# Pair tiles by way of a DRAM table, in place of copies inside SBUF

## What was changed

Each component is written whole to a DRAM table, 16 partitions of 4 x 4 KB, into the row order of the finished pair tile; a read of 128 rows then fills each pair tile. SyncE waits for a group's writes ahead of its reads. In the second half the writes stand ahead of the wait for the corrections of the first. Two waits of SyncE for landed tiles are dropped, and two semaphores of the attention are made one.

```diff
+        y0_tab = dram("y0_tab", (2, 2, 2, 2, R, 2, OB, 2, HALF), F32)
...
+            def pair_tiles(apart):
+
+                return [(bp, e0, e0 ^ apart) for bp in range(2) for e0 in range(2)]
+
             def by_pairs(half):
 
                 sp.wait_ge(y0hi_done, TPH * (half + 1))
                 sp.wait_ge(y0lo_done, TPH * (half + 1))
+                for apart in (1, 0):
+                    for bp, e0, e1 in pair_tiles(apart):
+                        for s, k in enumerate((NPAIR * bp + e0, NPAIR * bp + 2 + e1)):
+                            sp.dma_start(y0_tab[half, bp, e0, e1, :, s].rearrange("r q w t -> q r (w t)"),
+                                         plain[half][OB * k:OB * (k + 1)].bitcast(F32).rearrange("q r w t -> q r (w t)")).then_inc(y0_out[apart], 16)
                 if half:
                     sp.wait_ge(g_mm, HC)
                     sp.wait_ge(u_mm, HC)
                 for apart in (1, 0):
-                    for bp in range(2):
-                        for e0 in range(2):
-                            e1 = e0 ^ apart
-                            for i, k in enumerate((NPAIR * bp + e0, NPAIR * bp + 2 + e1)):
-                                for r in range(R):
-                                    at = OB * (2 * r + i)
-                                    sp.dma_start(by_pair[at:at + OB, bp, e0, e1].bitcast(F32), plain[half][OB * k:OB * (k + 1), r].bitcast(F32)).then_inc(yt_in[apart], 16)
+                    sp.wait_ge(y0_out[apart], 8 * 16 * (half + 1))
+                    for bp, e0, e1 in pair_tiles(apart):
+                        sp.dma_start(by_pair[:, bp, e0, e1].bitcast(F32),
+                                     y0_tab[half, bp, e0, e1].rearrange("r s q w t -> (r s q) w t")).then_inc(yt_in[apart], 16)
 
             by_pairs(0)
-            for of in yt_in:
-                sp.wait_ge(of, 8 * R * 16)
...
-                    for of in yt_in:
-                        sp.wait_ge(of, 2 * 8 * R * 16)
...
-                        pe.wait_ge(yt_in[e[0] ^ e[1]], 8 * R * 16 * (half + 1))
+                        pe.wait_ge(yt_in[e[0] ^ e[1]], 4 * 16 * (half + 1))
```

More of the change, by code:

```diff
@@ L465, in build_adaln_ffn @@
         nets_mm, nets_done = sem("nets_mm"), sem("nets_done")
-        att_max, att_exp, att_done = (sem(s) for s in ("att_max", "att_exp", "att_done"))
+        att_exp, att_done = sem("att_exp"), sem("att_done")
         attx_mm, attx_done, mix_done = (sem(s) for s in ("attx_mm", "attx_done", "mix_done"))
@@ L473, in build_adaln_ffn @@
         k_mm, k_done = sem("k_mm"), sem("k_done")
-        kara_in = sem("kara_in")
+        kara_in, y0_out = sem("kara_in"), [sem(f"y0_out{apart}") for apart in range(2)]
         yt_in = [sem(f"yt_in{apart}") for apart in range(2)]
@@ L891, in _ @@
             conv_hi(3)
-            act.wait_ge(att_max, 1)
+            act.wait_ge(att_done, 1)
             nc.scalar.activation(att, att_raw[:], ACT.Exp, bias=sm[:, 1:2], accum_out=sm[:, 2:3]).then_inc(att_exp, 1)
@@ L1112, in _ @@
             link(nc.vector.reduce_max(sm[:, 0:1], att_raw[:], axis=AX.X))
-            nc.vector.tensor_scalar(sm[:, 1:2], sm[:, 0:1], -1.0, None, ALU.mult).then_inc(att_max, 1)
+            nc.vector.tensor_scalar(sm[:, 1:2], sm[:, 0:1], -1.0, None, ALU.mult).then_inc(att_done, 1)
             magnitudes(2)
@@ L1582, in first_chunks @@
                 scale(2)
-                pe.wait_ge(att_done, 1)
+                pe.wait_ge(att_done, 2)
                 mm(SCALE_BANK[:, 0:NT * KC], sel[:, 0:P], att_by_tile[:].rearrange("n t k -> n (t k)"), start=True, stop=True).then_inc(attx_mm, 1)
```

## What the kernel has to compute

```python
# x: 32 x 32 x 512
x = x + _L0_ffn_ref(_L0_cond_ref(x, cond_128, conv weights, bias), w_gate, w_up, w_down)
x = x + _L1_ffn_ref(_L1_cond_ref(x, ...), gate_w, expert_w, expert_b)
# _L0_cond: grouped conv1d, 9 taps, 4 groups, + context + bias
# _L0_ffn: octonion linear layers on ternary weights, 512 -> 1366 -> 512
xp = x.reshape(B, T, 8, D // 8)                 # 8 components of 64 features
gate = oct_ternary_linear(xp, w_gate).reshape(B, T, -1)
up = oct_ternary_linear(xp, w_up).reshape(B, T, -1)
h = jax.nn.silu(gate) * up
out = oct_ternary_linear(h.reshape(B, T, 8, -1), w_down).reshape(B, T, D)
# _L1_cond: three small layers, softmax over 8 kernels, mixed 1x1 conv
# _L1_ffn: 32 experts of 512 x 512, the top 2 of each token
```

## The kernel as it stood

| what | value |
|---|---|
| median of three runs | 300.63 us |
| the profiled execution's own time; its span | 302.3 us; 300.3 us |
| TensorE matmul busy | 267.8 us (89%) |
| chain that ended last: SyncE's issues at L629 | 26% of the span |
| chain that ended last: TensorE | 26% |
| `by_pair<-plain` | 128 transfers of 64 KB |
| DMA, mean over the span | 234 GB/s |

### Its profile

The page is one execution under the profiler, slowest core; times in us unless marked ns, Lnnn a source line. Parts: engine busy times, 40 slices in busy tenths (PEclk is TensorE's granted clock), DMA queues, the critical chain, the costliest instruction groups (busy, mean ns, idle before and its releaser), DMA issues.

```text
span 300.3 us, 4921 instructions
## 1 busy us (share of the span) xinstructions
PE 267.8 (89%) x1719; PEld 161.1 (54%) x1719; DVE 141.8 (47%) x394; ACT 84.0 (28%) x146; POOL 88.3 (29%) x93
## 2 busy tenths in 40 slices
PE   7789949929999999997899966999999999998695
PEld 3368526617768777875777735433333433332382
DVE  3475823624653367357391422541447331341596
ACT  2274345605323212365431101221111111113200
POOL 1567960000020000000074612342776354212110
PEclk9979999978999999999999995999999999999999
DMA  7905565649960466566750699992699999996947
GB/s 275 384 0 99 96 104 98 103 75 331 342 246 29 88 104 105 93 104 103 283 210 4 221 385 421 421 387 76 194 364 413 422 417 415 419 414 278 384 190 272
DMA packets 23545, 70.31 MB, mean 234 GB/s; under 512 B 6476, under 2 KB 8300, under 8 KB 19169
## 3 DMA queue, kind: packets, MB, share of 16 engines
q1 hardware_dynamic: 18608, 59.64, 60.8%
q0 software_dynamic: 3472, 7.81, 7.1%
q10 hardware_dynamic: 1440, 2.56, 2.3%
HBM read 54.84 MB, written 13.47 MB: 227 GB/s over the span
## 4 chain that ended last, share of the span: by engine, by line
SPq 33%; PE 26%; DMA 18%; DVE 9%; issue 8%; POOL 4%; ACT 1%; POOLq 0%; DVEq 0%; ACTq 0%
SPq L629 26%; PE bank L1753 10%; SPq L660 5%; DMA wbuf<-in_w 5%; PE bank L1638 4%; DMA y_tab<-yv 4%; PE bank L1803 4%; DVE acc L1413 4%; POOL slots L775 3%; DMA xp_first<-in_xp 2%; PE bank L1438 2%; DMA r_tab<-res,recs 2%; DMA slots<-kept,sid 2%; DVE acc L1418 2%; DMA by_pair<-plain 2%
## 5 line engine op out<-in xcount | busy, mean ns | idle before, releaser
L1753 PE MATMUL bank<-wbuf,xT 128*32 128x512 f32 (+1 forms) x432 | 74.2, 598 | 3.9 <-DMA wbuf<-in_w 3.9
L1803 PE MATMUL bank<-md,hid 128*128 128x512 f32 x176 | 51.7, 426 | 0.2 <-DVE hid L1138 0.2
L1638 PE MATMUL bank<-by_pair,ty 128*128 128x512 f32 x128 | 33.7, 410 | 12.5 <-DMA by_pair<-plain 12.5
L1753 PEld LDWEIGHTS bank<-wbuf,xT 128*32 128x32 f32 (+1 forms) x432 | 20.2, 122 | 41.4 <-issue 40.4
L775 POOL DMA_INDIRECT slots<-kept,sid x16 | 16.2, 1015 | 83.0 <-DVE sid L1179 79.9
L1803 PEld LDWEIGHTS bank<-md,hid 128*128 128x128 f32 x176 | 31.8, 194 | 9.5 <-issue 4.6
L1215 DVE COPY xT<-bank 128x512 f32<-128x512 f32 x20 | 13.8, 692 | 46.2 <-PE bank L1726 46.1
L1638 PEld LDWEIGHTS bank<-by_pair,ty 128*128 128x128 f32 x128 | 24.6, 196 | 18.9 <-issue 13.8
L1002 ACT ACTIVATE res<-bank,recs 128x512 f32<-128x512 f32 x20 | 13.7, 687 | 73.3 <-PE bank L1753 73.3
L790 POOL DMA_INDIRECT r_tab<-res,recs x17 | 17.2, 1011 | 27.5 <-ACT res L1002 25.3
L1132 DVE TENSOR_TENSOR htmp<-bank,stmp 128x512 f32<-128x512 f32 x22 | 15.1, 691 | 21.4 <-PE bank L1638 13.3
(11 more groups left out here) (207 smaller groups left out, 319.6 us busy)
## 6 DMA issues: line engine op xcount, KB each, us to landing
wbuf<-in_w SPq DMA_DIRECT2D x32, 1024.0 KB, 18.1
by_pair<-plain SPq DMA_DIRECT2D x128, 64.0 KB, 2.4
r_tab<-in_zero SPq DMA_DIRECT2D x1, 4096.0 KB, 24.1
wbuf<-r_tab SPq DMA_DIRECT2D x8, 512.0 KB, 7.5
acc<-in_x SPq DMA_DIRECT2D x1, 2048.0 KB, 9.8
y_tab<-yv SPq DMA_DIRECT2D x8, 256.0 KB, 7.4
out<-acc ACTq DMA_DIRECT2D x8, 256.0 KB, 2.2
base<-in_base SPq DMA_DIRECT2D x3, 352.0 KB, 7.3
```

Of the source, the lines that this page charges most:

```text
L1638: v = mm(RING[u % 3][y_][:], ty[:, a, y_, bp, m], by_pair[:, bp, e[0], e[1], part], start=False, stop=(bp == 1 and part == 1), skip_group_ ...
L1753: v = mm(RS[t % 2][p0:p0 + w], xT[x_slot(t)][:, c, p0:p0 + w], wbuf[buffer(r)][:, c], start=(c == 0), stop=(c == DC - 1))
L1803: v = mm(DN[j % 2][:], hid[:, t, part, c], md[:, c], start=(c == 0 and part == 0), stop=(c == HC - 1 and part == 1))
```

## Forecast, written ahead of the run

TensorE was taken to wait for the pair tiles. Slow writes, then reads, would put it 16 us behind in the first half and about 30 after the second; later stages absorb a few us: 325 us, range 288 to 335.

## Timing with the edit

New time over old: 1.0481, so slower.

The changed kernel took 315.64 us (median; 315.21 to 316.37), the kernel before 300.86 us on the same chip: a ratio of 1.0481, 95% interval 1.0407 to 1.0556. It is slower by 14.8 us. Some executions of a kernel run in a slower state with a lower granted clock; ratios and intervals in this document are of the fast executions alone, medians of all, so a ratio need not be the quotient of the medians beside it. The span of the profiled execution went from 300.3 to 313.5 us.

The account below looks back on a forecast made before the run.

Parts of the forecast that it names:

- The writes keep near the old pace: Writes of each half to the DRAM table: slow out of 16 partitions as the old copies were, about 38 us per half.
- The later stages: Stages after the corrections: a chain of loads that should absorb a few us of the delay.
- The middle figure: Writes at 163 GB/s, the old copies' rate scaled to a DMA share of 1: about 307 us in all.
- The reads stand behind all sixteen writes: DMA queue in each half: pair-tile reads wait for all its writes; in the first half 2 MB then takes 5 us.
- The slow matmuls: Eight TensorE matmuls after the longest wait for tiles take 3.75 us, others about 2.1; 1.8 us to gain without waits.
- the fast case: Writes at the full 417 GB/s, ten us: all three waits (12.5 us) and 1.8 us of matmuls go, 287 us.
- The strongest way to the other side: Four pieces per engine and transfer bring the writes to 417 GB/s, so all three TensorE waits go: 287 us.

## Review

### Why the prediction was right, and where its size was off

The prediction said 325 us, between 288 and 335. Measured were 315.64 us against 300.86, slower by 14.8 us.

**The main cause.** A half's sixteen writes move 4 MB (16 x 256 KB), each write out of 16 neighbouring partitions, at 152 GB/s on average, so that issuing them takes 25.9 us, and all reads stand behind them. The first corrections of a half then wait 17.58 us in the first half and 7.91 us in the second, 25.5 us in all, where the copies cost 12.5 us of waits. These 13.0 us, with one more group of matmuls that ran slow behind a wait (3.75 us where it took 2.08), make 14.7 us; measured at the last corrections, the change is 14.6 us behind. With as many bytes written to the same table out of all 128 partitions, the rate was 374 GB/s, the issues took 10.4 us, no correction waited, and the last corrections began at 135.34 us instead of 163.76 (149.18 in the kernel before). That run's pair tiles held other rows and its later stages another load, so it shows the stage and not the total. It also wrote pieces of 2 KB in place of 4 KB. With nothing changed but which sixteen partitions a write reads (eight apart, in place of neighbours), the rate was 226 GB/s and the last corrections began at 144.63 us, again ahead of the kernel before.

**The order makes the slow writes cost.** The pair tiles come in two groups. In the first half the first group's corrections began at 44.67 us with the copies and at 58.46 us with the change, because its reads stand behind the second group's writes too; the second group then waited no more (6.40 us before). With each group's reads issued behind its own eight writes, and the writes as slow as ever (147 GB/s), the first corrections began at 44.68 us and the kernel took 303.93 us against 303.21 for the kernel before, run beside it. So the loss needs both: slow writes, and the first group's reads behind the second group's writes. Without the second the measured total is level; without the first the stage is ahead, and the total is not known.

**"The writes keep near the old pace": right in kind, mis-sized.** The prediction inferred from the old copies (96 GB/s at a DMA share of 0.59, against 417 GB/s for full-height loads) that the pace is not issue alone, and took 38 us for the writes of a half. That is 64 issues of 589 ns; 4 MB at the 96 GB/s it named would take 44 us, and the copies of a half were in fact issued over 42.25 us. In the change the last writes left the queue near 51 us, by the step in the rate, 30 us after the first issue at 21.07. This is the term that was mis-sized. One write by itself does keep the old pace (109 GB/s from 22 to 24 us, when the first one runs), but the row of sixteen averages 152, with stretches of about 205. So the corrections began at 58.46 us, where 67 was forecast, and at 144.14 us, where 162 was. Part of the second miss is the first carried on: that half's writes began at 106.69 us and not near 117. The loss was forecast as 16 us in the first half and 14 in the second, and measured 7.4 and 7.2. The later stages, which were to absorb a few us, gave back 1.4 us between the last corrections and the end of the span.

**The middle figure was too cheap for its rate.** At 163 GB/s (the old copies' rate scaled to a DMA share of 1) the prediction put the time at 307 us; at 152 GB/s it came to 315.64. With 4 MB of writes, 2 MB of reads and their landing, the first tiles came 37.4 us after the first issue (58.46 - 21.07), where that case had allowed about 33 (an estimate: 25.7 us of writes and 7 of reads and landing). These 4 to 5 us, once per half, about make up the difference.

**"The reads stand behind all sixteen writes": confirmed.** The first read was issued at 46.96 us, yet the rate stayed at 150 GB/s until about 51 us and only then rose to 338 GB/s; the reads took 7.4 us to land at the median.

**The slow matmuls.** The prediction counted 1.8 us once (its rows give 1.7), for the wait that would go in the fast case. In fact both halves now pay it, where before only the first did. While TensorE waited, its granted clock stood at 0.50, the lower of its two levels (1.2 GHz), and the eight matmuls behind each wait took 3.75 us instead of about 2.0. In the kernel before only one of the three waits was followed by that.

**The strongest way to the other side did not come, but its mechanism is real.** The prediction gave 287 us if the writes reached the full rate. From 128 partitions they did, with the waits gone and the last corrections 13.8 us ahead of the kernel before. What failed was its condition that four pieces of 4 KB for each DMA engine would be enough: the change has them, and moved 152 GB/s.

**Which partitions, and not only how many.** With sixteen partitions eight apart in place of sixteen neighbours, and all else alike, the rate rose to 226 GB/s and the issue time fell to 17.5 us. The Trainium skill's page "SBUF — State Buffer", section "Door 1: The DMA port swizzle", says that partitions reach the DMA through 16 ports, that sixteen neighbours share four of them and that a transfer's rate goes with the ports that it reaches; by its formula, sixteen partitions eight apart reach eight. The order of the three rates here (152, 226, 374 GB/s) agrees. For partitions 0 to 15 in one transfer the page gives 104 GB/s: the stretch in which the first write runs, out of those partitions, agrees with 109, while the row of sixteen writes averaged 152. That ports are the reason is the page's statement; the runs show only that the choice of partitions sets the rate.

**What stays open.** Why the row of writes goes half as fast again as the old copies (152 against 96 to 99 GB/s) is shown only in part: its rate swings between about 107 and 205 GB/s. Consecutive writes take their bytes from different partitions and may overlap where these don't hinder each other, but no run tried another order of the components. How much of the step from 226 to 374 GB/s is due to the partitions, and how much to the smaller pieces and the unbroken target, was not separated either. Nor was the total measured for writes from 128 partitions with the right rows in the tiles.

### What to carry to other kernels

Fewer and larger transfers need not help if each still reads only a few neighbouring partitions: read the DMA share beside the GB/s. If 0.6 of the engines' time moves 100 GB/s where other transfers get 417, expect a full share to come far short of 417; here it came to 152. A trip through DRAM moves every byte twice through one queue, so count what stands ahead of the first read that anybody waits for, and issue each group's reads ahead of the next group's writes. Value the result at the wait that ends last in that stage: 80 issues fewer (48 for 128) were worth nothing here, and first tiles that came 14 us later in the first half cost 7.4 us there, since the second group's wait of 6.40 us went.

### What the runs showed of the hardware

The rate at which SBUF is read by transfers of 256 KB depended on which partitions they name: 152 GB/s for 16 neighbours, 226 GB/s for 16 that are eight apart, 374 GB/s for 128 (there in pieces of 2 KB, else of 4 KB), with the DMA engines 0.91 to 1.01 busy in all three. The 152 are an average over a row of such transfers out of changing partitions, in which stretches of 2 us ranged from 107 to 205 GB/s. A share near 1 thus does not mean that the engines move what they can. The slow rate reached SyncE as well: an issue of 256 KB took 1.6 us out of 16 neighbours and 0.65 us out of 128 partitions (10.37 us for sixteen).
